# Edge bias of two graph attentions accumulated in PSUM by TensorE instead of added by VectorE

### What does this kernel compute?

```python
def _gat_attention(self_feat, cond_adj, label_bias, Wq, bq, Wk, bk, Wout, bout):
    kv = self_feat[:, :ng]                      # ng = 20 keys
    qh = (self_feat @ Wq.T + bq).reshape(B, N, H, dh)   # H = 16, dh = 8
    kh = (kv @ Wk.T + bk).reshape(B, ng, H, dh)
    aff = jnp.einsum('bnhd,bmhd->bnhm', qh, kh) * (1.0 / np.sqrt(dh))
    mask = cond_adj[:, :, None, :] > 0
    aff = jnp.where(mask, aff, NEG) + label_bias[:, :, None, :]   # NEG = -9e15
    w = jax.nn.softmax(aff, axis=-1)
    out_t = jnp.einsum('bnhm,bmf->bnhf', w, kv)
    out = jnp.einsum('bnhf,hgf->bnhg', out_t, Wout) + bout.reshape(H, F // H)
    return out.reshape(B, N, F)

output = self_feat
for d in range(2):
    A = adj_f if d == 0 else jnp.swapaxes(adj_f, 1, 2)
    A = A[:, :, :NONGT, :]
    cond = A.sum(-1)
    vb = A @ w_bias + b_bias
    output = output + _gat_attention(self_feat, cond, vb, Wq[d], bq[d], Wk[d], bk[d], Wout[d], bout[d])
```

### What was edited?

VectorE's addition of `edgeb` goes. For each graph attention and chunk TensorE first multiplies the identity with `edgeb`, broadcast over the four heads (320 columns), into each of the two banks, and the products of the scores accumulate onto it. VectorE takes the maximum and subtracts it straight from PSUM. A semaphore `edge_done` for each chunk tells TensorE that `edgeb` is there. The order of the stages of all four engines is written anew; the first tables are cut here to their first lines.

```diff
@@ -87,15 +87,15 @@
 TURNS = {
-    "pe": "0310002111 0022112333 2201003310 2202201120 3213312301 3030003100 0112110112 2122102210 2302003100 "
-    "dve": "20312310s0 3s01302131 ss0s2s210s 1001220312 212s03s303 3220110s02 0s30130101 2132s12313 123s2s203s "
...
+    "pe": "0120001112 3002213313 2200003311 0211022032 1331232130 2300300200 0202302202 3001033033 0011110011 "
+    "dve": "0101232031 20102321s0 0s113s3000 2213311220 02s333s101 20s0203130 21020232s3 2312321s30 s03s3s10ss "
...
@@ -571,7 +571,7 @@
                             last = dve.tensor_tensor(both.rearrange("p (t g) s -> p t g s", g=2)[:, :, b2, :],
                                                      edges[own, tc, :], ebias[own, tc, :], ALU.add)
                     chain(last)
-                    at[c]["edgeb"] = step(dve.transpose(edgeb[c][:, 1, :, :], edgeb[c][:, 0, :, :]))
+                    dve.transpose(edgeb[c][:, 1, :, :], edgeb[c][:, 0, :, :]).then_inc(edge_done[c], 1)
 
             def split(dst, src, k, done):
 
@@ -679,36 +679,21 @@
                     return bank[c][h][:, 0:G * R * kn]
 
                 def wgt(h):
-                    return w[c][:, h, :, :, 0:kn]
+                    return w[c][:, h, :, :, 0:kn].rearrange("p g r k -> p (g r) k")
 
                 def groups(h):
-                    if a == 0:
-                        return psum(h).rearrange("p (g k) -> p g k", k=kn)
-                    return wgt(h).rearrange("p g r k -> p (g r) k")
-
-                def bias(h):
+                    return psum(h).rearrange("p (g k) -> p g k", k=kn)
+
+                def largest(h):
                     dve.wait_ge(logits[c], PAIRS * a + h + 1)
-                    dve.wait_ge(dve_step, at[c]["edgeb"])
-                    eb = edgeb[c][:, a - 1, :, 0:kn].unsqueeze(2).to_broadcast([P, G, R, kn])
-                    at[c]["biased", h] = step(
-                        dve.tensor_tensor(wgt(h), psum(h).rearrange("p (g r k) -> p g r k", g=G, r=R),
-                                          eb, ALU.add))
-
-                def largest(h):
-                    if a == 0:
-                        dve.wait_ge(logits[c], h + 1)
-                    else:
-                        dve.wait_ge(dve_step, at[c]["biased", h])
                     at[c]["max", h] = step(dve.tensor_reduce(mx[c][:, h, :], groups(h), AX.X, ALU.max))
 
                 def less(h):
                     dve.wait_ge(dve_step, at[c]["max", h])
-                    dve.tensor_tensor(wgt(h).rearrange("p g r k -> p (g r) k"), groups(h),
+                    dve.tensor_tensor(wgt(h), groups(h),
                                       mx[c][:, h, :].unsqueeze(2).to_broadcast([P, G * R, kn]),
                                       ALU.subtract).then_inc(sub_done[c], 1)
 
-                if a > 0 and i < PAIRS:
-                    bias(i)
                 if 1 <= i <= PAIRS:
                     largest(i - 1)
                 if i >= 2:
@@ -952,6 +937,12 @@
                         pe.wait_ge(v_in[c], 3)
                     if a == 2:
                         pe.wait_ge(y_done[c], 4)
+                    if a > 0:
+                        pe.wait_ge(edge_done[c], 1)
+                        for h in range(PAIRS):
+                            pe.matmul(bank[c][h][:, 0:G * R * kn].rearrange("p (g r k) -> p g r k", g=G, r=R), ident,
+                                      edgeb[c][:, a - 1, :, 0:kn].unsqueeze(2).to_broadcast([P, G, R, kn]),
+                                      start=True, stop=False)
                 for b4 in range(BT):
                     b = BT * t + b4
                     for j in range(J):
@@ -960,7 +951,8 @@
                         last = pe.matmul(
                             bank[c][j // 2][slot:slot + S, R * kn * g:R * kn * (g + 1)],
                             qT[i][c][rows4, S * b:S * b + S],
-                            kx[i][c][rows4, b, :, 0:kn], start=True, stop=True)
+                            kx[i][c][rows4, b, :, 0:kn], start=(a == 0),
+                            stop=(a == 0 or (t == T - 1 and b4 >= BT - 2)))
                         if b == CB - 1 and j % 2 == 1:
                             last.then_inc(logits[c], 1)
```

More of the change, by code:

```diff
@@ L89 @@
 TURNS = {
-    "pe": "0310002111 0022112333 2201003310 2202201120 3213312301 3030003100 0112110112 2122102210 2302003100 "
[L91 to L94, removed]
-    "dve": "20312310s0 3s01302131 ss0s2s210s 1001220312 212s03s303 3220110s02 0s30130101 2132s12313 123s2s203s "
-            "sss10s1s30 3s20120123 1003200111 3123222230 1103333001 0012211002 2232030100 3331301210 1013231021 "
-            "2123203030 3200103121 2010110133 0121213020 3123223213 1323223332 032213323",
-    "pool": "0312001001 2223211333 0123000001 1111022221 3123330301 3033012222 0311232300 112323",
+    "pe": "0120001112 3002213313 2200003311 0211022032 1331232130 2300300200 0202302202 3001033033 0011110011 "
+            "1102101021 1233120111 0032111232 2012220222 3013322300 3022332001 2333223311 2213032200 0330213102 "
+            "3111212120 2333030003 1201110313 3233222123 2213111133 331133",
+    "act": "0001112220 0300332112 1102332313 2300002220 2033330001 1110001010 0111021112 2222232001 1302202233 "
+            "3133322132 3233000111 1322333200 0011133322 2211113333",
+    "dve": "0101232031 20102321s0 0s113s3000 2213311220 02s333s101 20s0203130 21020232s3 2312321s30 s03s3s10ss "
+            "1ss1sssss0 s100100012 2103112300 2220031011 2220320223 3000202233 1301100220 3330202202 0002110312 "
+            "0203101320 2101212132 2312313132 3223103131 2232113131 3333113133 121313313",
+    "pool": "0123001110 0122223333 0231000000 0011111111 2222222203 3303233303 1232001133 221313",
 }
@@ L253, in build @@
          x_ready, var_done, xn_done, xm_done, v_in, sub_done, y_done, side,
-         rstd_done, vb_pool, pool_add, stored) = (sems(n) for n in (
+         rstd_done, vb_pool, pool_add, edge_done, stored) = (sems(n) for n in (
              "turned", "qkv_mm", "logits", "pt_mm", "pv_mm", "up_mm", "down_mm", "one_mm",
@@ L257, in build @@
              "x_ready", "var_done", "xn_done", "xm_done", "v_in", "sub_done", "y_done", "side",
-             "rstd_done", "vb_pool", "pool_add", "stored"))
+             "rstd_done", "vb_pool", "pool_add", "edge_done", "stored"))
         turned_at = _ordinals("mask", "x0", "gate0", "x1", "gate1", "self", "x2", "x3")
```

### What does the profiler show before the change?

The page is one execution under the profiler, slowest core; times in us unless marked ns, Lnnn a source line. Parts: engine busy times, 40 slices in busy tenths (PEclk is TensorE's granted clock), DMA queues, the critical chain, the costliest instruction groups (busy, mean ns, idle before and its releaser), DMA issues.

```text
span 168.9 us, 5533 instructions
## 1 busy us (share of the span) xinstructions
PE 137.8 (82%) x2180; PEld 109.3 (65%) x2180; DVE 127.6 (76%) x439; ACT 94.3 (56%) x206; POOL 75.9 (45%) x260
## 2 busy tenths in 40 slices
PE   6959995799695988999998796864959648889893
PEld 4659872687574766867987575653847336569792
DVE  0486289999996899996239466997897989999701
ACT  3599826199993362527899995462451121373160
POOL 2185006057776113002777877888851331312300
PEclk9975557699999699999999999997896995999999
DMA  6999100000000000000000000000000000000102
GB/s 158 311 400 334 36 2 0 4 2 6 4 0 4 4 0 4 2 0 0 0 4 2 4 0 4 8 0 8 4 8 0 2 4 0 0 2 4 61 1 62
DMA packets 4490, 6.11 MB, mean 36 GB/s; under 512 B 688, under 2 KB 3920, under 8 KB 4208
## 3 DMA queue, kind: packets, MB, share of 16 engines
q1 hardware_dynamic: 3728, 5.47, 9.4%
q10 hardware_dynamic: 736, 0.30, 0.7%
HBM read 5.24 MB, written 0.52 MB: 34 GB/s over the span
## 4 chain that ended last, share of the span: by engine, by line
PE 42%; DVE 29%; ACT 14%; issue 7%; DMA 5%; SPq 1%; POOL 0%; DVEq 0%; POOLq 0%
ACT kx L475 6%; DMA w1s<-in_w 5%; PE bank L960 4%; PE bank L928 4%; PE bank L995 4%; PE bank L986 4%; PE bank L971 4%; PE bank L855 3%; PE bank L930 3%; DVE xm L662 3%; DVE st L625 2%; DVE xm L666 2%; ACT kx L489 2%; PE bank L862 2%; PE bank L894 2%
## 5 line engine op out<-in xcount | busy, mean ns | idle before, releaser
L284 POOL COPY vb<-vS 32x64 f32<-32x64 f32 x192 | 47.3, 246 | 29.1 <-DVE vS L671 17.0
L363 POOL TENSOR_TENSOR rstd<-var,half 128x2 f32<-128x2 f32 x16 | 11.6, 728 | 30.1 <-DVE var L637 18.6
L475 ACT ACTIVATE kx<-bank,kbias,cst 128x160 f32<-128x160 f32 (+1 forms) x48 | 20.9, 526 | 0.0
L494 ACT ACTIVATE pr<-bank,col 128x256 f32<-128x256 f32 x32 | 13.2, 474 | 12.1 <-PE bank L995 12.1
L971 PE MATMUL bank<-cst,pr 128*128 128x128 f32 x96 | 15.9, 305 | 4.9 <-ACT pr L485 2.7
L489 ACT ACTIVATE kx<-bank 128x512 f32<-128x512 f32 x24 | 13.5, 607 | 10.3 <-PE bank L971 10.2
L465 ACT ACTIVATE qT<-bank,bqs 128x256 f32<-128x256 f32 x16 | 7.6, 476 | 17.5 <-PE bank L930 17.5
L971 PEld LDWEIGHTS bank<-cst,pr 128*128 128x128 f32 x96 | 11.7, 154 | 7.1 <-ACT pr L485 4.3
L960 PE MATMUL bank<-kx,qT 32*32 32x80 f32 (+1 forms) x768 | 12.8, 247 | 4.0 <-issue 1.7
L485 ACT ACTIVATE pr<-pr 128x320 f32<-128x320 f32 (+1 forms) x24 | 11.8, 538 | 4.8 <-DVE pr L706 4.8
L960 PEld LDWEIGHTS bank<-kx,qT 32*32 32x32 f32 x768 | 9.4, 103 | 6.8 <-issue 3.6
(11 more groups left out here) (168 smaller groups left out, 330.6 us busy)
## 6 DMA issues: line engine op xcount, KB each, us to landing
adjs<-in_adj SPq DMA_DIRECT2D x1, 1408.0 KB, 11.1
w1s<-in_w SPq DMA_DIRECT2D x1, 1152.0 KB, 7.6
w3s<-in_w SPq DMA_DIRECT2D x1, 1024.0 KB, 9.4
w2s<-in_w SPq DMA_DIRECT2D x1, 512.0 KB, 10.1
out<-xres SPq DMA_DIRECT2D x4, 128.0 KB, 1.8
xin<-in_x ACTq DMA_DIRECT2D x2, 128.0 KB, 3.1
xin<-in_x SPq DMA_DIRECT2D x2, 128.0 KB, 2.7
rowb<-in_rows SPq DMA_DIRECT2D x1, 256.0 KB, 10.5
```

The source lines that it names most:

```text
L284: return eng.tensor_copy(vb[buf(a)][c][S * r:S * r + S, :, b4, :, DH * r:DH * r + DH], src[:, :, :, DH * r:DH * r + DH])
L363: pool.tensor_tensor(rstd[c][:, :], var[c][:, :], half[:, :], ALU.pow).then_inc(rstd_done[c], 1)
L475: last = act.activation(kx[i][c][:, :, r, 0:kn], b_hi[c][:, 0:CB * kn].rearrange("p (b k) -> p b k", k=kn), ACT.Identity, bias=kbias[:, a, ...
L494: act.activation(hid[c][:, i, :], quarter[(i + 2) % 4][c], ACT.Gelu, bias=colof(name, i)).then_inc(gelu_done[c], 1)
```

### How long did it take before?

| | |
|---|---|
| median of 3 executions | 171.63 us (171.18 to 172.83) |
| profiled execution | 170.66 us, its span 168.9 us |
| TensorE products busy | 137.8 us (82%), 2180 |
| VectorE busy | 127.6 us (76%), 439 instructions |
| ScalarE busy | 94.3 us (56%), 206 |
| GpSimd busy | 75.9 us (45%), 260 |
| chain that ended last | TensorE 42%, VectorE 29%, ScalarE 14%, issue 7% |
| granted clock, mean | 0.899 |

### Did it help?

Run time went down by 3.3%.

The changed kernel took 166.88 us, the median of 4 executions (165.44 to 168.52), against 172.06 us before: a ratio of 0.967 with a 95% interval of 0.958 to 0.977. Measured again on another occasion it took 167.36 us against 170.08 us, a ratio of 0.978 (0.968 to 0.988). The profiled execution took 166.4 us, its span is 164.6 us. Medians are over all executions, ratios and intervals over those within 1.5% of the fastest of their kernel.

What follows compares the result with a forecast made beforehand. It took VectorE to lead from 100 us to about 158 us; half of 4.5 us of additions lost left about 2.3 us off 171.6, plus or minus 1.5 us for the tables: likeliest 169.3 us, range 165.6 to 172.6 us.

Steps and rivals of the forecast that it cites:

- the instructions alone would gain 2.3 us: Graph attentions: ten additions, 4.5 us, come off VectorE from 100 us on; half counted as lost, about 2.3 us gained.
- half of 4.5 us: Ten additions after 100 us; half their time counted as lost to products ahead of the scores and interleaving of four chunks.
- VectorE leads the chain of waits from 100 us on: From 100 to about 158 us VectorE, busy 8.0 to 9.0 of 10 us, was said to lead the chain.
- a product takes 0.47 us, 7.6 us in all: Sixteen identity products of 320 columns on TensorE, scaled from 378 ns for 256 columns; as much as VectorE gives up.
- maximum and subtraction cost nothing more from PSUM: Graph attentions' softmax on VectorE: maximum of 320 columns from PSUM about 0.42 to 0.48 us, nothing lost.
- the new tables are worth plus or minus 1.5 us: New order tables also move stages that the additions don't touch; taken as plus or minus 1.5 us.
- The rival, in which TensorE becomes the queue of all four chunks at 174 us: Graph attentions: scores start about 0.9 us later each, some 3 us along the chain; slower by over 1% given 0.17.

Runs made afterwards that it cites:

- the run meant for it: Changed instructions in the old order, VectorE's first split of the shared product moved behind the first normalizations; 174.35 us, ratio 1.038 to the kernel before.

### Why was the prediction right in direction and missed its steps?

The forecast was 169.3 us, 2.3 us off 171.6, in a range of 165.6 to 172.6 us; measured were 166.88 us and, again, 167.36 us. The direction and the range held. The reasons did not, and the hit is in part luck: the gain that was counted for the instructions isn't there, and what gained was counted as nothing.

- Main cause. The gain needs the new order of the stages together with the new instructions. With the old order put back the changed kernel took 171.08 us, a ratio of 1.013 to the kernel before; with VectorE's additions put back beside the products 176.74 us, 1.042; with the products left out 170.50 us, 1.006; whole it is at 0.967 and 0.978. The order decides what lies on the chain that ended last. In the old order the additions held 1.4 of their 7.1 us on it, and the products that replace them 9.7 us. In the new order the additions held 6.8 of 7.7 us, the products in the changed kernel 1.3 us; there GpSimd's copies of the values hold 35% of the chain from 75 to 138 us. These chains come from one profile of each kernel.

- Where the time went. In the traces, from the last masking of the input to the last residual sum, the changed kernel is 2.1 us shorter (1.3 us in its second profile): in the first the graph layer takes 4.8 us more, the last block 6.9 us less (23.8 against 30.7 us). The chunks leave the graph layer over 29.3 us instead of 14.7. In all five kernels with the new order they left over 29 to 36 us and the last block took 23.8 to 25.5 us; in all four with the old one over 14 to 15 us, and it took 30.7 to 31.3 us.

- That the instructions alone would gain 2.3 us: wrong. With the new instructions in the old order the kernel took 171.08 us where the one before took 169.17, 1.3% slower. There VectorE's relief was worth 1.8%, some 3 us instead of 4.5 (173.82 us with additions and products, 171.08 us with the products alone), and the products cost 3.1%, some 5 us, which is more than all of it. The forecast let the products and the interleaving take only half of 4.5 us.

- That VectorE leads the chain of waits from 100 us on: misread. In the profile of before, TensorE's lines hold half of that chain from 100 to 121 us, and the additions only 4% of it from 88 to 124 us. VectorE leads from there on, where two of the sixteen additions are left.

- That a product takes 0.47 us, 7.6 us in all: mis-sized, 10.3 us in all, 0.64 us each. The row of 256 columns had 378 ns a record and two records a product; over the whole span of the kernel before it is

```profile
L1003 PE MATMUL bank<-pr,w1s 128*128 128x256 f32 x32 | 8.5, 379 | 0.0
```

for 16 products. Scaled by busy time over products, 8.5 us / 16 x 320 / 256 = 0.66 us. The Trainium skill, "FP8 and Floating Point Precision", section "TensorE Precision Notes", says that a true 32-bit product takes four passes; an estimate from it, 4 x 320 columns at 2.4 GHz, is 0.53 us, and the trace's 0.64 us lies above it.

- That maximum and subtraction cost nothing more from PSUM: right, 482 and 479 ns against 474 and 526 ns from SBUF.

- That the new tables are worth plus or minus 1.5 us: this is the step that hid the gain. On the new instructions the order moved the ratio from 1.013 to 0.967 or 0.978, some 3.5 to 4.6%, about 6 to 8 us. It was taken as noise around the change, and was the larger half of it.

- The rival, in which TensorE becomes the queue of all four chunks at 174 us: right for the old order in mechanism, where all sixteen products lay on the chain, but the loss was about 2 us and not 3. In the new order TensorE was just as full, 33.6 of 35 us from 75 to 110 us (before 31.2), yet the graph layer ended at 118.5 us behind the last masking without the products and at 118.0 us with them.

- What was not in the prediction at all is the clock, and how much of the gain is its doing stays open. With the products left out, the kernel in the new order took 170.5 us instead of 167 us: TensorE idled 3.4 us, the granted clock fell to 1.2 GHz for some microseconds, several times, and its median was 0.899 instead of 0.94. The Trainium skill, "TensorE: Matmul & The Clock Gate", section "What's actually happening", says that the clock follows how busy the engine has been lately; the trace agrees, 1.00 before that idle time and 0.50 behind it. The kernel before ran at mean clocks of 0.880 to 0.928, the changed one at 0.937 to 0.969. Where they come nearest no gain shows: before took 166.60 and 167.75 us at 0.928, the changed kernel 167.35 to 169.85 us at 0.937 to 0.939. A shorter time and a higher clock came together, and no run parts them. Sixteen such products placed under the exponentials raised the clock to 0.939 and took 1.1 us off, with 10.4 us of them on the chain; in the old order, with the additions kept, the products held the clock and the time rose.

What stays open too is how much of the order's gain comes from the start, where the first copy of the values begins 10.4 instead of 11.8 us behind the last masking; the run meant for it moved other stages too. And 2.2 us of the 4.3 us between the two profiled executions lie ahead of everything changed. That speaks for the smaller gain, a ratio of 0.978, but the overlapping intervals do not settle it.

### What carries over to other kernels?

When a change moves work between engines and the order of the stages is written anew with it, cost the two apart and then together: here the new instructions alone were 1.3% slower, the new order alone gained nothing in four executions, and both together gained 2 to 3%. Take the price of a step from its share of the chain that ended last, not from its busy time, and take it again for each order: 7.1 us of additions held 1.4 us of the chain in one order, and nearly all of themselves in the other. Where several chunks share the engines, look at how far apart they leave a layer: a last chunk that ends later can still end the kernel sooner. And count a product's busy time over the number of products in the source, not the mean of its records.

### What did the runs show of the hardware?

- TensorE's granted clock fell to 1.2 GHz behind an idle time of 3.4 us in the middle of a busy kernel. It did not fall from 105 to 140 us in the changed kernel, whose longest wait there was 1.0 us. With 10.3 us of useful TensorE work left out the kernel took 170.5 us instead of 166.9 and 167.4 us.
- One kernel, the one with the products under the exponentials, took 165.5 to 173.4 us in ten executions, in step with its mean granted clock of 0.956 to 0.91. A part of such a difference can fall before 20 us: the same twelve records of 32 columns took 1.50 us in the profile of the changed kernel and 2.74 us in that of the kernel before.
- A maximum of 320 columns took 482 ns from PSUM and 474 ns from SBUF, a subtraction 479 and 526 ns: PSUM was hardly dearer to read, or not at all.
- A 32-bit product of 128x128 weights with 320 columns left two records and took 0.64 us of TensorE's busy time, one of 256 columns 0.53 us.
